# GpSimd's scatters held behind TensorE's outputs, and ScalarE's output copy moved to the head of its step, in a mixture-of-experts stage

**Profiler page.** How to read it: one execution, slowest core, us unless ns; L and a number is a source line. 1 busy time by engine, 2 the same in 40 slices (tenths; PEclk the granted TensorE clock), 3 DMA queues, 4 the chain that set the end, 5 groups by cost and what they waited for, 6 DMA issues and landing times. The chain is left out here.

```text
span 1379.0 us, 30666 instructions
## 1 busy us (share of the span) xinstructions
PE 1132.0 (82%) x8007; PEld 1038.4 (75%) x8008; DVE 1018.5 (74%) x2346; ACT 800.1 (58%) x1489; POOL 822.6 (60%) x902
## 2 busy tenths in 40 slices
PE   7699999999999999999998921999999999990000
PEld 6588898889888888888897821999999999990000
DVE  3789888988898888889887474556566666650999
ACT  3468556855685666567655550677777777770000
POOL 1523666866776586668665574577777777772000
PEclk9799999999999999999999855899999999995555
DMA  6001121221222121212211836566666666649998
GB/s 218 0 16 32 62 66 59 78 70 52 79 69 77 44 87 62 77 46 85 70 59 51 322 121 175 167 193 194 189 197 195 195 193 192 195 144 306 412 413 330
DMA packets 119840, 192.81 MB, mean 140 GB/s; under 512 B 17378, under 2 KB 93420, under 8 KB 118384
## 3 DMA queue, kind: packets, MB, share of 16 engines
q1 hardware_dynamic: 82672, 114.03, 25.9%
q0 software_dynamic: 26112, 67.68, 13.5%
q10 hardware_dynamic: 11008, 10.52, 2.3%
HBM read 101.09 MB, written 95.26 MB: 142 GB/s over the span
## 5 line engine op out<-in xcount | busy, mean ns | idle before, releaser
L1451 POOL DMA_INDIRECT expert_rows<-y,dest x288 | 286.2, 994 | 119.4 <-issue 84.3
L1180 POOL DMA_INDIRECT lists<-rows,slot x256 | 294.6, 1151 | 74.7 <-issue 71.1
L1356 PE MATMUL ps<-xt_hi,keys 128*128 128x128 f32 x1152 | 225.2, 282 | 0.0
L1356 PEld LDWEIGHTS ps<-xt_hi,keys 128*128 128x128 f32 x1152 | 189.8, 195 | 0.0
L1427 DVE TENSOR_TENSOR xt_lo<-ps,xt_hi 128x512 fp32r<-128x512 f32 x144 | 99.6, 692 | 112.8 <-ACT xt_hi L1384 112.1
L1356 PE MATMUL ps<-xt_lo,keys 128*128 128x128 f32 x576 | 160.1, 278 | 0.0
L582 PE MATMUL ps<-wv_hi,k_hi 128*128 128x256 f32 x512 | 147.5, 288 | 2.0 <-DVE k_lo L892 2.0
L584 PE MATMUL ps<-wv_lo,k_hi 128*128 128x256 f32 x512 | 144.8, 283 | 0.0
L586 PE MATMUL ps<-wv_hi,k_lo 128*128 128x256 f32 x512 | 144.7, 283 | 0.0
L1396 ACT ACTIVATE y<-ps 128x512 f32<-128x512 f32 x144 | 86.1, 598 | 70.3 <-PE ps L1372 68.0
L1504 DVE SCALAR_TENSOR_TENSOR resid<-ye,gates,resid 128x256 f32 (+1 forms) x256 | 101.7, 480 | 33.9 <-DMA ye<-expert_rows 33.3
(11 more groups left out here) (202 smaller groups left out, 3404.2 us busy)
## 6 DMA issues: line engine op xcount, KB each, us to landing
xr<-lists SPq DMA_DIRECT2D x288, 130.0 KB
ye<-expert_rows SPq DMA_DIRECT2D x32, 1024.0 KB, 20.5
x_sb<-in_x SPq DMA_DIRECT2D x16, 512.0 KB, 3.8
residual<-xp SPq DMA_DIRECT2D x16, 512.0 KB, 4.6
experts_raw<-in_expert_in SPq DMA_DIRECT2D x8, 1024.0 KB, 16.7
resid<-residual SPq DMA_DIRECT2D x4, 2048.0 KB, 16.2
out_dram<-resid ACTq DMA_DIRECT2D x32, 256.0 KB, 8.2
expert_rows<-y,dest POOLq DMA_INDIRECT x288
```

Source lines behind the costliest of these rows:

```text
L1180: pool.indirect_dma_start(lists, bass.IndirectOffsetOnAxis(ap=slot[:, q, n:n + 1], axis=0), rows[:, q, n // TOPK, :], None).then_inc(held_ ...
L1356: mm = pe.matmul(ps[:, H + q % HBANKS, c], keys[:, q, s, half, k * DE:(k + 1) * DE], m[:, q, k, c], start=n == 0, stop=n == 3 * KD - 1)
L1451: pool.indirect_dma_start(expert_rows, bass.IndirectOffsetOnAxis(ap=dest[:, r, s:s + 1], axis=0), y[:, r, s, :], None, bounds_check=OUT_RO ...
```

**Starting point.**

| what | value |
|---|---|
| time, median of 3 runs | 1378.82 us (1376.2 to 1378.84) |
| time of the profiled execution | 1380.87 us |
| its span in the profile | 1379.0 us |
| PE busy over the span | 1132.0 us (82%) |
| DVE busy | 1018.5 us (74%) |
| ACT busy | 800.1 us (58%) |
| POOL busy | 822.6 us (60%) |
| `expert_rows<-y,dest`, L1451 on POOL | 288 instructions, 286.2 us |

**Computes.**

```python
x = x + _L0_attn_ref(_layernorm(x), ...)           # time mix and channel mix
xt = _layernorm(x).reshape(-1, D)                  # N = 8192, D = 256
gates = sigmoid(einsum('nd,ed->ne', xt, expert_sel))
sel_val, sel_idx = top_k(gates, 4)
gate_full = zeros_like(gates).at[arange(N)[:, None], sel_idx].set(sel_val)
scores = relu(einsum('nd,edf->nef', xt, keys)) * gate_full[:, :, None]
out = x + einsum('nef,efv->nv', scores, values)
```

**Change tried.** ScalarE's step did, in this order: high part of the transposed rows (step i), high part of the hidden sums (i-2), copy of the output sums (i-4), copy of the keys (i). Now the copy of the output sums comes first. GpSimd, ahead of the scatters of each even step i, also waits until TensorE's output sums of step i+3 are done (`y_done` at i+4, at most 144). For that wait GpSimd's last eight steps are written out, where they were inside the loop.

```diff
+    HELD_STEPS, HOLD = 2, 4
...
             def step(i, r, ring):
+                if lagging(i, Y_LAG):
+                    b, q = i - Y_LAG, (r - Y_LAG) % RING
+                    act.wait_ge(y_done, b + 1)
+                    after(act, sent[q], 16 * SUB * (ring if r >= Y_LAG else ring - 1))
+                    act.activation(y[:, q].rearrange("p s d -> p (s d)"), ps[:, Y + q % YBANKS, :],
+                                   ACT.Copy).then_inc(ycopy_ready, 1)
                 if enters(i):
...
-                if lagging(i, Y_LAG):
-                    b, q = i - Y_LAG, (r - Y_LAG) % RING
-                    act.wait_ge(y_done, b + 1)
-                    after(act, sent[q], 16 * SUB * (ring if r >= Y_LAG else ring - 1))
-                    act.activation(y[:, q].rearrange("p s d -> p (s d)"), ps[:, Y + q % YBANKS, :],
-                                   ACT.Copy).then_inc(ycopy_ready, 1)
...
             def step(i, r, ring):
                 settled_on(pool, ycopy_ready, i + 1, dest_ready)
+                if r % HELD_STEPS == 0:
+                    ahead = i + HOLD
+                    settled_on(pool, y_done, min(ahead, NSTEPS) if isinstance(ahead, int) else ahead)
                 for s in range(SUB):
...
-            loop(pool, step)
+            for i in range(RING):
+                step(i, i, 0)
+            with pool.Fori(1, NSTEPS // RING - 1) as ring:
+                for r in range(RING):
+                    step(RING * ring + r, r, ring)
+            for i in range(NSTEPS - RING, NSTEPS):
+                step(i, i % RING, i // RING)
```

**Estimate beforehand.** The prediction took TensorE to bound the expert phase, GpSimd hardly freer, with the step unchanged. Stalls of 0 to 3 us and 1 to 2 us at the end gave +1 to +5 us; it forecast 1380.5 us, range 1371 to 1391.

**After the run.** The kernel now needs 0.90% more time.

The changed kernel takes 1390.5 us (median; 1388.17 to 1392.98) against 1378.7 us before (1376.07 to 1380.78): the ratio is 1.0090, with a 95% interval of 1.0077 to 1.0103, so it is slower by 11.8 us. The other 3.9 us of the difference between the medians lie in where the two profiled executions stand among their runs, and no trace resolves them.

What follows compares the result with a forecast made beforehand.

Steps and rivals of the forecast that it cites:

- TensorE bounds the phase: Expert phase: TensorE is the bound, busy 98.54 of 100 us at full granted clock.
- the steady rate: Expert phase: the time per step stays near 2.60 us, as the change takes no work from TensorE or GpSimd.
- the slack: Expert-phase steps: rows' low part comes about 2.2 us later, TensorE wants it two steps on, some 0.8 us remains.
- The term: Expert phase: an allowance of 0 to 3 us for stalls where the loops turn round.
- its own sum of 1 to 5 us: Whole kernel: loss of +1 to +5 us, from stalls in the loops and what is left at the phase's end.
- The price of the end: End of expert phase: held scatters finish 4 to 7 us later, mostly hidden behind the `resid` load; 1 to 2 us left.
- The strongest way to the other side: Expert phase: hold and freed ScalarE remove most of TensorE's 1.5 us idle per 100, giving 1373 us; chance of faster 0.31.

**Why the prediction was wrong.**

The forecast was a small loss, 1380.5 us; the measured time is 1390.5 us, 11.8 us above before where 1.7 us was forecast.

**The main cause.** TensorE's queue is held up longer in its steps, mostly at its wait for the low part of the hidden sums: 15.4 us over the phase, of which 7.2 us come back because its register loads took less time. In each step TensorE's queue reads the expert numbers of the output sums into registers. In program order this register load stands behind the waits of the hidden sums, and one of these waits is for the low part that VectorE made of the hidden sums two steps before. The change makes that part about 2 us later: it ended 5.06 us ahead of the start of the same step's output copy before, and 3.04 us in the changed kernel. Before, no load of the 132 in the middle of the phase began less than 1.6 us after the part had ended. In the changed kernel 81 began within 0.33 us of its end: the queue stood at the wait. Load and register work (at least 0.53 and 0.84 us) fill the 1.37 us of the hidden sums even when the load is quick, so a late or slow load leaves TensorE idle.

The traces give the sum. From the first of the 144 register loads to the last, each step is the load and what the queue does or waits for until the next one:

| kernel | first load to last | in the loads | outside them |
|---|---|---|---|
| before | 377.2 us | 91.8 us | 285.4 us |
| changed | 385.5 us | 84.6 us | 300.8 us |
| copy at the head alone | 403.7 us | 110.3 us | 293.4 us |
| hold alone | 383.4 us | 91.6 us | 291.8 us |
| copy at the head alone, load ahead of the waits | 373.3 us | 83.5 us | 289.8 us |

Before, the time outside the loads is nearly fixed: for each place in the round of eight steps its average lies within 0.02 us of its least, but for the turn of the loop. In the changed kernel it grew by 15.4 us, while the loads themselves got quicker by 7.2 us. That leaves 8.3 us; the first load began 1.2 us earlier, so the last output sum came about 7.0 us later. Both parts of the change have a share: outside the loads the copy at the head alone adds 8.0 us, and the hold alone 6.4 us. With the register load moved ahead of the waits the changed kernel took 1384.92 us in place of 1390.5 us, so 5.6 us of its loss hang on where the load stands.

**Why the copy alone costs more.** With the copy at the head alone the kernel took 1405.7 us, 26.6 us more than before. Here the smaller share is the late part (outside the loads +8.0 us) and the larger is slow loads (+18.5 us): 94 of 144 took over 0.7 us, against 51 before and 24 in the changed kernel. With the register load moved ahead of the waits as well it took 1375.55 us, while the same move in the kernel before gave 1.7 us. So the loss runs over the register load; but of the 30.4 us that the stretch became shorter by the move, 26.8 us are quicker loads. Whether an early load that stays slow would be hidden was not tested.

**Why the change shows 11.8 us and not 26.6.** With the hold added to the copy the loads took 25.7 us less in sum, and 7.5 us more passed outside them. The loads' times go with the scatters' starts. With the copy alone GpSimd starts a scatter about 1 us after each output copy. Register loads that began within 0.45 us of a scatter's start took 0.84 us on average with the copy alone, those that began 0.45 to 1.05 us behind it 0.54 to 0.55 us before, with the copy alone and with the change. In the changed kernel 94 loads of 137 fall in that good stretch, against 31 of 140 with the copy alone. (With the hold alone it is 52 of 137, about as before: the good phase belongs to the two parts together.) That the loads are quicker is measured; that the shift of the scatters makes them so fits the counts but is only argued, since no run moved the scatters without also delaying what waits for them.

**Step by step.** That TensorE bounds the phase and that its clock stays full was right (97.12 us busy of 100, clock 1.00). That the steady rate would stay near 2.60 us a step was wrong: from the first register load to the last a step took 2.64 us before and 2.70 us in the changed kernel, between 1100 and 1200 us the count of matmuls fell by 3%, and the last output sum came 7.0 us later.

The step that failed is the slack. The forecast gave the low part of the transposed rows 0.8 us of room and allowed 0 to 3 us for stalls. For that part it was about right: the hidden sums began on average 3.1 us after its end before, and 1.05 us in the changed kernel. But the part that comes last is the low part of the hidden sums, at 0.54 us on average and 0.15 us at least, and the forecast never priced it. Nor did it look at the register load that stands behind that wait and needs a head start of its own. The term was 7.0 us in the profiled run of the change and 25.0 us with the copy alone (last output sum at 1269.4 against 1244.4 us). The forecast of 1.7 us also took the low end of its own sum of 1 to 5 us.

The hold was only priced at the end of the phase, and it costs in the steps as well. VectorE may overwrite a destination once the scatter of eight steps before has landed, and with the scatters 8.4 us behind the output copies (1.5 us before) it waited 24.7 us for that between 800 and 1200 us. With the hold alone the kernel took 1385.17 us, 6.1 us more than before; with twice the slots for destinations the changed kernel took 1385.97 us in place of 1390.5 us, which bounds what the wait costs there. From the end of GpSimd's instruction for a step's second scatter to VectorE's next use of its slot it was 2.0 us on average in the changed kernel, and 3.0 us from that instruction's start. The Trainium skill, in "DMA: Bandwidth & Descriptors", section "Anatomy of one DMA — SWDGE (gpsimd) path", puts the fixed cost of such a DMA near 2.0 us, most of it until the write is confirmed; this trace comes to that when the instruction's own 0.98 us are left out.

The price of the end was nearly right, 1 to 2 us forecast and 0.95 us measured. The last scatter began 11.6 us behind the last output sum in place of 5.8 us, within the 4 to 7 us forecast as its delay, and VectorE's first sum of the combine phase came 30.4 us behind it in place of 29.5 us. That most of the delay hides behind the load of `resid` is as forecast; no run took that load away.

The strongest way to the other side, that freeing ScalarE of its wait in mid-step wins back TensorE's idle time, did not come. That idle time was the turn of the loop and the register load: with the load moved ahead of the waits in the kernel before, the idle time ahead of the output sums fell from 8 to under 1 us, while idle time ahead of the hidden sums grew and the kernel gained 1.7 us.

**What to carry to other kernels.**

A wait in an engine's queue holds back everything behind it, register loads too: when a producer moves later, look at what stands behind the wait and how much head start that needs, not only at whether the data come in time. Put register loads ahead of waits that they don't depend on; here that made a 26.6 us loss vanish, though mostly because the loads then took less time. So measure how long a small load takes as well as when it starts: the same load took 0.53 to 1.02 us. A buffer that is eight steps deep for one user may be the shortest for another: before holding back a DMA, list all who wait for its landing.

**What the runs showed of the hardware.**

- TensorE's load of two expert numbers into registers took at least 0.53 us and up to 1.02 us. The Trainium skill, in "DMA: Bandwidth & Descriptors", section "Latency and other measured facts", gives about 600 ns as the floor of such a load; the shortest here is 0.53 us, which is lower and is what counts for this kernel.
- In all traces of this case these loads were slower on average when an indirect scatter of GpSimd started just ahead of them or during them: with the copy at the head alone 0.82 us against 0.56 us, in the kernel before 0.66 us against 0.56 us (a scatter that starts between 0.45 us before and 0.54 us after the load does, against all others). SyncE's loads show the same with the copy at the head alone: 0.48 us at 0.6 to 1.05 us behind a scatter's start, 0.79 us at 0.15 to 0.3 us. Why they slow down was not tested.
- The turn of a loop of eight steps cost TensorE about 0.7 us (0.68 us a round with the early register load), some 11 us over the phase.
- TensorE's queue needed 1.79 to 2.04 us from the end of one such load to the start of the next in the kernel before, turns of the loop aside, where it never stood at the wait for the low part. So a slow load lengthens the step: from load to load it took 2.67 us where the load took over 0.7 us, and 2.47 us elsewhere.
